# Attention kernel with pre-norm: token transposes moved to another PSUM bank, side steps laid anew, and separate signals for the q and k stacks

## The diff under test

- The `ht` transposes leave `STEPS` and `ps_side`. They go into `ps_heads`, the bank of the value product, in slots 29 and 30 of phase 0 and slots 5 and 6 of phase 1, once VectorE has read the bank. The later turns of the inverse row sums wait for ScalarE's copies of them.
- The remaining eight side steps of a phase get new slots. The output projection of unit 2 moves to the start of the next phase 0. The last batch has a table of its own. The slots of the layer-norm statistics and of ScalarE's b copies are new.
- `stacked` is split: q and k copies signal apart. The high part of step 2 (q) waits only for q copies of step 0, that of step 3 (k) for k copies of step 1.
- In the first stack, ScalarE issues the eight k copies of heads 0 and 1 ahead of its first exponential; SyncE issues 5 q copies in all and the k copies of heads 2 and 3 instead of all k copies.
- SyncE and GpSimd programs are unrolled over the batches instead of looping.

```diff
-STEPS = (
-    (("qk", 0, (1, 1, 2, 2)), ("o", 3, (5, 6, 7, 7)), ("qk", 1, (9, 9, 10, 10)), ("qk", 2, (12, 13, 14, 15)),
-     ("qk", 3, (17, 17, 18, 18)), ("v", 0, (20, 20, 21, 21)), ("v", 1, (23, 23, 25, 25)),
-     ("ht", 0, (27, 27, 27, 27)), ("ht", 1, (28, 28, 28, 28)), ("ht", 2, (29, 29, 29, 29)),
-     ("ht", 3, (30, 30, 30, 30))),
-    (("qk", 0, (1, 1, 2, 2)), ("v", 0, (4, 4, 5, 5)), ("qk", 1, (6, 6, 7, 7)), ("v", 1, (9, 9, 10, 10)),
-     ("o", 0, (13, 14, 15, 15)), ("qk", 2, (17, 17, 18, 18)), ("qk", 3, (20, 21, 22, 22)),
-     ("o", 1, (25, 25, 26, 26)), ("o", 2, (29, 29, 30, 30))),
+    (("o", 2, (1, 2, 3, 3)), ("qk", 0, (4, 4, 5, 5)), ("o", 3, (7, 7, 7, 8)), ("qk", 1, (9, 10, 12, 12)),
+     ("qk", 2, (14, 14, 15, 15)), ("qk", 3, (16, 17, 18, 18)), ("v", 0, (20, 21, 21, 21)),
+     ("v", 1, (22, 22, 25, 26))),
+    (("qk", 0, (0, 1, 1, 2)), ("v", 0, (4, 4, 5, 5)), ("qk", 1, (6, 6, 6, 7)), ("qk", 2, (8, 9, 9, 10)),
+     ("o", 0, (13, 13, 13, 14)), ("qk", 3, (16, 17, 17, 18)), ("v", 1, (20, 21, 23, 26)),
+     ("o", 1, (28, 28, 29, 30))),
+LAST_STEPS = (("o", 0, (13, 13, 14, 14)), ("o", 1, (21, 21, 22, 22)), ("o", 2, (29, 29, 30, 30)))
+
+HT_ROWS = {(0, 29): 0, (0, 30): 1, (1, 5): 2, (1, 6): 3}
+HT_UNITS = {(0, 3): 2, (1, 0): 4}
...
-STATS = {i: t for t, i in enumerate((10, 12, 13, 15, 18, 20, 21, 23))}
+STATS = {i: t for t, i in enumerate((3, 7, 8, 10, 20, 22, 23, 24))}
...
+        def stack_count(n, g, h, fills, steps_more=0):
+
+            count = (fills * CHUNKS + steps_more) * STEP_DMAS
+            if g == 0:
+                first = PARTS - POOL_COPIES if n == "q" else 0 if h < ACT_HEADS else PARTS
+                count += first - CHUNKS * STEP_DMAS
+            return count * 16
...
             sp.wait_ge(lo_done, QK_STEPS - 1)
-            for h in range(PARTS):
-                stack_start(sp, stacked[0][h], h, "q", range(POOL_COPIES, PARTS))
+            stack_start(sp, stacked["q"][0][0], 0, "q", range(POOL_COPIES, PARTS))
             sp.wait_ge(lo_done, QK_STEPS)
-            for h in range(PARTS):
-                stack_start(sp, stacked[0][h], h, "k", range(PARTS))
+            for h in range(1, PARTS):
+                stack_start(sp, stacked["q"][0][h], h, "q", range(POOL_COPIES, PARTS))
+                if h >= ACT_HEADS:
+                    stack_start(sp, stacked["k"][0][h], h, "k", range(PARTS))
...
+            act.wait_ge(lo_done, QK_STEPS)
+            for h in range(ACT_HEADS):
+                stack_start(act, act_stacked[h], h, "k", range(PARTS))
             for m in range(EXP_AHEAD):
                 exp(m, m)
...
                     for h in range(PARTS):
-                        if s == 0:
-                            act.wait_ge(stacked[g][h], stack_count(g, b + 1))
-                        elif s == 2:
-                            act.wait_ge(stacked[ng][h], stack_count(ng, nb, 2))
+                        if s < 2:
+                            act.wait_ge(stacked[n][g][h], stack_count(n, g, h, b + 1))
+                        else:
+                            act.wait_ge(stacked[n][ng][h], stack_count(n, ng, h, nb, 1))
                     high_part(nb, ng, s, hi[s % 2][:])
...
+                if (g, i) in HT_ROWS and not last:
+                    s = HT_ROWS[g, i]
+                    pe.wait_ge(normed, (b + 1) * TILES + (s // DCH + 1) * PARTS)
+
+                    pe.wait_ge(heads_normed, unit(b, g, u))
+                    pe.wait_ge(ht_done, (b + 1) * HT_STEPS + s)
+                    for t in range(PIECES):
+                        turn_ht(s, t)
```

More of the change, by code:

```diff
@@ L56 @@
 STEPS = (
[7 rows of a table removed]
-)
+    (("o", 2, (1, 2, 3, 3)), ("qk", 0, (4, 4, 5, 5)), ("o", 3, (7, 7, 7, 8)), ("qk", 1, (9, 10, 12, 12)),
[4 more added lines that the diff above has]
+     ("o", 1, (28, 28, 29, 30))),
+)
+LAST_STEPS = (("o", 0, (13, 13, 14, 14)), ("o", 1, (21, 21, 22, 22)), ("o", 2, (29, 29, 30, 30)))
+HT_ROWS = {(0, 29): 0, (0, 30): 1, (1, 5): 2, (1, 6): 3}
+HT_UNITS = {(0, 3): 2, (1, 0): 4}
 START_STEPS = (("ht", 0), ("ht", 1), ("qk", 0), ("ht", 2), ("ht", 3), ("qk", 1), ("qk", 2), ("qk", 3),
                ("v", 0), ("v", 1))
-STATS = {i: t for t, i in enumerate((10, 12, 13, 15, 18, 20, 21, 23))}
-ACT_COPIES = {(g, at[-1] + 1) for g in range(PHASES) for kind, _, at in STEPS[g] if kind != "ht"} | {(0, i) for i in STATS}
+STATS = {i: t for t, i in enumerate((3, 7, 8, 10, 20, 22, 23, 24))}
+ACT_COPIES = (
+    (6, 8, 10, 11, 13, 16, 19, 20, 23, 24, 26, 27),
+    (0, 1, 4, 9, 11, 13, 15, 18, 22, 26, 27, 28, 31),
+)
 def steps(g, first, last):
-    return [(kind, s, at) for kind, s, at in STEPS[g]
-            if not (first and g == 0 and kind == "o")
-            and not (last and (kind == "ht" or g == 1 and kind in ("qk", "v")))]
+    if last and g == 1:
+        return LAST_STEPS
+    return [(kind, s, at) for kind, s, at in STEPS[g] if not (first and g == 0 and kind == "o")]
 def side_work(g, i, first, last):
@@ L165, in gnn_kernel @@
         LN_STEPS = 7
+        POOL_COPIES, ACT_HEADS = 3, 2
+        STEP_DMAS = PARTS
         qk_weights_in = sem("qk_weights_in")
@@ L171, in gnn_kernel @@
         res_in = [sem(f"res_in{i}") for i in range(2)]
-        stacked = [[sem(f"stacked{g}_{h}") for h in range(PARTS)] for g in range(PHASES)]
-        start_stacked = [sem(f"start_stacked{h}") for h in range(PARTS)]
+        stacked = {n: [[sem(f"{n}_stacked{g}_{h}") for h in range(PARTS)] for g in range(PHASES)] for n in "qk"}
+        pool_stacked = [sem(f"pool_stacked{h}") for h in range(PARTS)]
+        act_stacked = [sem(f"act_stacked{h}") for h in range(ACT_HEADS)]
         out_stored = sem("out_stored")
@@ L225, in next_phase, with out_count @@
             return (b, 1) if g == 0 else (b + 1, 0)
-        def held(eng, count):
-            return count if isinstance(count, int) else eng.snap(eng.to_reg(count))
+        def out_count(b, g, s):
+            return b * UNITS + (s + 1 - UNITS if g == 0 else s + 1)
         def slots(slot):
@@ L264, in stack_step @@
                                   parts[r][h * HEAD_DIM:(h + 1) * HEAD_DIM, :].bitcast(F32)
-                                  ).then_inc(stacked[g][h], 16)
+                                  ).then_inc(stacked[n][g][h], 16)
         block = ctx.enter_context(nc.Block())
@@ L276, in load_res, with store @@
                              ).then_inc(res_in[u % 2], 16)
[L278 to L282, removed]
             def stack(bg, g, s):
-                wait(lo_done, qk_step(bg, g, s) + 1)
+                sp.wait_ge(lo_done, qk_step(bg, g, s) + 1)
                 stack_step(sp, g, s)
-            def store(b, u, more):
-                wait(out_ready, b * UNITS + (u + 1))
+            def store(b, u):
+                sp.wait_ge(out_ready, b * UNITS + (u + 1))
                 sp.dma_start(out_v[b, :, u * UNIT_TILES:(u + 1) * UNIT_TILES, :], res[:, u % 2]
                              ).then_inc(out_stored, 16)
-                if more:
-                    wait(out_stored, (b * UNITS + (u + 1)) * 16)
-                    load_res(*((b, u + 2) if u + 2 < UNITS else (b + 1, u + 2 - UNITS)))
+                nb, nu = (b, u + 2) if u + 2 < UNITS else (b + 1, u + 2 - UNITS)
+                if nb < BATCH:
+                    sp.wait_ge(out_stored, (b * UNITS + (u + 1)) * 16)
+                    load_res(nb, nu)
             def load_weights(n, src, done):
@@ L325, in _ @@
             sp.wait_ge(ht_turned, HT_STEPS)
             load_x(1)
[L328 to L358, removed]
+            for b in range(BATCH):
+                for g in range(PHASES):
+                    nb, ng = next_phase(b, g)
+                    sp.wait_ge(scores_done, row(b, g, 0) + 1)
+                    for kind, s, _ in steps(g, b == 0, b == BATCH - 1):
+                        if kind == "qk":
+                            stack(nb, ng, s)
+                            if g == 1 and s == 1 and b + 2 < BATCH:
+                                sp.wait_ge(ht_turned, (b + 2) * HT_STEPS)
+                                load_x(b + 2)
+                        elif kind == "o":
+                            store(*((b - 1, s) if g == 0 else (b, s)))
@@ L359, in _ @@
+            store(BATCH - 1, UNITS - 1)
             sp.wait_ge(out_stored, BATCH * UNITS * 16)
@@ L367, in _ @@
             pool.memset(ln["power"][:], -0.5).then_inc(ln_chain, 1)
-            def own():
-                pool.wait_ge(ident_ready, 1)
             def deviations(base, tiles, moments_count):
-                count = held(pool, moments_count)
-                own()
-                pool.wait_ge(moments_done, count)
+                pool.wait_ge(moments_done, moments_count)
                 mean, var = mean_var[:, tiles, 0], mean_var[:, tiles, 1]
@@ L388, in deviations @@
                 pool.tensor_tensor(t2, t1, var_eps, ALU.mult).then_inc(ln_chain, 1)
-                count = held(pool, base + 5)
-                own()
-                pool.wait_ge(ln_chain, count)
```

(85 more changed lines are left out.)

## What the kernel has to compute

```
h = relu(layernorm(x))                                  # x: 8 x 1024 x 256
q, k, v = h @ Wq + bq, h @ Wk + bk, h @ Wv + bv         # 8 heads of 32
scores = q @ k.T / sqrt(32) + (1 - adj) * -1e9          # adj: 1024 x 1024
out = softmax(scores) @ v
return x + out @ Wo + bo
```

## The kernel as it stood

| what | value |
|---|---|
| time, median of 3 | 1222.38 us (1217.54 to 1224.61) |
| the profiled execution | 1217.43 us, span 1215.5 us |
| PE (TensorE) busy | 1152.9 us, 95% |
| ACT (ScalarE) busy | 1026.3 us, 84% |
| DVE (VectorE) busy | 958.9 us, 79% |
| POOL (GpSimd) busy | 131.5 us, 11% |
| granted TensorE clock, mean | 0.99 of full speed |

### One profiled run, no edit

One profiled execution on the slowest core, in us unless ns is written; L12 is line 12 of the kernel. 1 busy time (PEld: TensorE's weight loads), 2 busy tenths in 40 slices (PEclk: granted clock), 3 DMA queues, 4 the chain that ended last, 5 costly groups with the idle time before them and its releaser, 6 DMA issues.

```text
span 1215.5 us, 28626 instructions
## 1 busy us (share of the span) xinstructions
PE 1152.9 (95%) x10756; PEld 881.5 (73%) x10756; DVE 958.9 (79%) x1739; ACT 1026.3 (84%) x1891; POOL 131.5 (11%) x234
## 2 busy tenths in 40 slices
PE   5699999999999999999999999999999999999997
PEld 4467777777777777777776777767777677777665
DVE  4778788788887788877887888878788788886885
ACT  2589888898888888898888988889888898889885
POOL 3102001020011101030011200002001020010001
PEclk9799999999999999999999999999999999999999
DMA  8523223322323223332233232333223312333001
GB/s 265 159 70 84 68 75 95 78 72 71 96 80 88 68 73 96 80 87 71 69 90 88 70 86 73 93 83 88 70 71 96 79 36 71 88 88 85 21 19 36
DMA packets 76591, 99.47 MB, mean 82 GB/s; under 512 B 17969, under 2 KB 43697, under 8 KB 76465
## 3 DMA queue, kind: packets, MB, share of 16 engines
q1 hardware_dynamic: 75888, 96.15, 29.8%
q0 software_dynamic: 576, 1.57, 0.5%
HBM read 22.15 MB, written 8.39 MB: 25 GB/s over the span
## 4 chain that ended last, share of the span: by engine, by line
PE 75%; ACT 9%; SPq 7%; DVE 4%; DMA 2%; issue 2%; POOL 0%; ACTq 0%; DVEq 0%; POOLq 0%
PE ps_turn L688 24%; PE ps_scores L674 17%; PE ps_heads L748 17%; PE ps_side L695 7%; SPq L263 6%; PE ps_side L704 4%; PE ps_side L722 4%; ACT rows L459 4%; ACT turned_a L465 3%; DMA k_stack<-k_lo 2%; ACT ht L481 1%; SPq L255 1%; DVE rows L535 1%; DVE turned_b L542 1%; DVE heads_t L578 1%
## 5 line engine op out<-in xcount | busy, mean ns | idle before, releaser
L535 DVE CUSTOM_DVE_ANT_0 rows<-ps_scores,mask 128x1024 f32<-128x1024 f32 x512 | 622.2, 1215 | 30.3 <-PE ps_scores L674 18.8
L459 ACT ACTIVATE rows<-rows,row_min 128x1024 f32<-128x1024 f32 x512 | 591.4, 1155 | 15.4 <-DVE row_min L535 15.4
L688 PE MATMUL ps_turn<-ident_r,rows_raw 128*128 128x128 f32 x4096 | 476.7, 259 | 33.0 <-ACT turned_a L465 25.8
L688 PEld LDWEIGHTS ps_turn<-ident_r,rows_raw 128*128 128x128 f32 x4096 | 397.8, 141 | 136.0 <-issue 73.0
L465 ACT ACTIVATE turned_a<-ps_turn 128x512 f32<-128x512 f32 x512 | 306.6, 599 | 86.8 <-PE ps_turn L688 85.4
L674 PE MATMUL ps_scores<-k_stack,q_stack 128*128 128x512 f32 x1024 | 361.2, 434 | 10.5 <-DMA k_stack<-start_k_lo 10.5
L542 DVE COPY turned_b<-ps_turn 128x512 f32<-128x512 f32 x320 | 220.3, 688 | 130.3 <-PE ps_turn L688 130.3
L674 PEld LDWEIGHTS ps_scores<-k_stack,q_stack 128*128 128x128 f32 x1024 | 154.1, 190 | 13.0 <-issue 8.3
L426 POOL COPY inv_wide<-row_inv 128x256 f32<-128x256 f32 x64 | 25.5, 399 | 1020.4 <-DVE row_inv L572 965.2
L748 PE MATMUL ps_heads<-turned_a,v 128*32 128x256 f32 x2048 | 123.8, 382 | 1.0 <-ACT inv_wide L485 1.0
L748 PE MATMUL ps_heads<-turned_b,v 128*32 128x256 f32 x2048 | 123.8, 382 | 0.0
(11 more groups left out here) (59 smaller groups left out, 559.6 us busy)
## 6 DMA issues: line engine op xcount, KB each, us to landing
q_stack<-q_hi SPq DMA_DIRECT2D x240, 64.0 KB, 2.0
q_stack<-q_lo SPq DMA_DIRECT2D x240, 64.0 KB, 2.0
k_stack<-k_hi SPq DMA_DIRECT2D x240, 64.0 KB, 2.0
k_stack<-k_lo SPq DMA_DIRECT2D x240, 64.0 KB, 2.0
res<-in_x SPq DMA_DIRECT2D x32, 256.0 KB, 2.7
out<-res SPq DMA_DIRECT2D x32, 256.0 KB, 2.2
xn<-in_x SPq DMA_DIRECT2D x7, 1024.0 KB, 5.4
mask<-in_adj SPq DMA_DIRECT2D x1, 3584.0 KB, 14.6
```

The costliest lines, as they stand in the source:

```text
L459: nc.scalar.activation(rows[:, m % RING, :], rows[:, m % RING, :], ACT.Exp, bias=row_min[:, m % RING:m % RING + 1], scale=-1.0, accum_out= ...
L535: nc.vector.tensor_tensor_reduce(out=rows[:, m % RING, :], in0=ps_scores[m % 2][:], in1=mask[:, qt, :], scale=1.0, scalar=START_MIN, op0=A ...
L688: tr = nc.tensor.transpose(ps_turn[half][:, k, :].bitcast(F32R), rows_raw[:, i % RING, kt * P:(kt + 1) * P], ident_r[:])
```

## Timing with the edit

Faster: a run takes 2.9% less time than it did.

The kernel takes 1185.37 us after the change (median, 1184.45 to 1186.36), against 1219.96 us before (1217.46 to 1224.61) on the same chip: a ratio of 0.9712, with a 95% interval from 0.9676 to 0.9749. In the experiments' runs the kernel before had medians of 1217.4 and 1217.8 us, so some 2 us of the 34.6 are its own spread. That spread goes with TensorE's granted clock: beside the experiments the kernel before took 1215.4 us in the execution with a mean granted clock of 0.993 and 1221.4 and 1222.4 us in the two with 0.986, while every execution of the kernel after has 0.993. The profiled executions have spans of 1215.5 and 1184.2 us, 31.3 us apart.

The account below looks back on a forecast made before the run. The prediction took TensorE, busy 95% of the span, to bound the kernel. Its terms summed to 1222.4 - 18 - 2 - 2 = 1200 us, with a range from 1190 to 1213 us.

Parts of the forecast that it names:

- The shared signal gives 18 us: High part of q, second half of tokens: without its wait for k copies, 20 us saved, less some 2 us.
- The k write six slots after its copies would find them landed or nearly so: High part of k: written six slots after its copies began, against five for the old wait, it should hardly wait.
- The gain can only come out of TensorE's idle time: Whole kernel: TensorE is busy 95% of the span with unchanged work, so only its idle time can shrink.
- Token transposes in pairs give 2 us: End of phase 0: four token transposes in a row cost TensorE 0.59 us; pairs shrink this, 2 us for seven batches.
- Three issuers bring the start 2 to 3 us forward: Start: TensorE waits for k copies issued by one queue; shared among three issuers, work starts 2 to 3 us earlier.

## Afterwards

### Why the prediction was wrong in size and right in direction

The kernel went from 1219.96 to 1185.37 us, 34.6 us less, where 1200 us had been forecast, from 1222.4, with 1190 as the low end. The main cause of the gain is the one that had been named. One semaphore counted the copies of q and of k together, so ScalarE held back the high part of q, and with it the transposes' copies that TensorE needs, until k copies had landed. Giving the two their own signals, with nothing else changed, took the kernel from 1217.4 to 1197.1 us: 20.3 us.

- *The shared signal gives 18 us (8 waits of 2.5 us, less 2).* Right in mechanism; that the size came near owes something to luck. TensorE's eight stops were 1.33 to 2.66 us long, 16.6 us together and not 20. By an estimate of each slot's own work, the slots that they stand in lost 17.9 us, and 0.7 us with the signals apart, so hardly anything had to be taken off. The rest had not been counted: in the profiled execution the granted clock fell twice from 2.4 to 1.2 GHz for 3.4 us just after this wait, and with the wait gone it did not. With the signals joined again in the new kernel it took 1308.8 us, so nothing hides the wait.
- *The k write six slots after its copies would find them landed or nearly so.* Right: ScalarE stood 5.5 us in six times for it, and TensorE's longest wait for ScalarE to copy transposes out was 0.6 us.
- *The gain can only come out of TensorE's idle time.* This is the step that failed, and with it the sum left the new slots out. Idle time fell by 18.2 us and busy time by 13.1 us, with the same 10,756 matmuls. Matmuls overlap in their records, so a hold-up of a few tenths of a us between two slots counts as busy: with no idle time noted, two slots took 2.0 and 2.1 us for the work of one that took 1.52 us. Of the 13.1 us, 4.7 went with the signals apart, the two stretches at half clock among it, and 6.2 with the new slots. From the first transposes of the exponentials to the last, 511 slots with the same work, TensorE took 1159.6 us before and 1128.0 us after, which is the whole change of the span. The Trainium skill (Perfetto Trace Analysis, Identifying the Most-Contended Engine) warns that matmul busy share is no good measure of how close a kernel is to roofline, because matmuls are pipelined. This case agrees: TensorE was 95% busy before, and yet 13.1 us of the gain came out of its busy time.
- *The new slots of the side work.* No term of the sum had them, by that same step. With every old slot put back the new kernel takes 1192.2 us and with the new ones 1184.2 us (both with SyncE issuing the first k copies): 8.0 us, of which 5.4 us are gone if only the rule for who copies the b halves is put back. The two traces are 7.3 us apart, 6.2 us in busy time and 1.1 us in idle time. Four pieces of the output projection and their slots took 6.07 us spread one, one, two with VectorE doing every copy, and 5.45 us as three, one, none with ScalarE taking two of the copies.
- *Token transposes in pairs give 2 us.* The mechanism held and the term was too small: 3.4 us, added to signals apart (1197.1 to 1193.7 us). It had been sized by the 0.59 us of idle time in one place; by the estimate of each slot's own work, the slots around it lost 2.04 us a batch before and 1.67 us with the pairs, and the second phase of a batch 1.65 and 1.51 us.
- *Three issuers bring the start 2 to 3 us forward.* No gain, and in the traces the other sign. With SyncE issuing all first k copies again the new kernel took 1184.2 us, 1.1 us less than with ScalarE's help, with ranges that touch; its first transposes came at 42.60 us against 44.53 us. The median from issue to landing of the k copies of the low part was 6.5 us from ScalarE and 4.8 us from SyncE, against 3.3 us from SyncE with no third issuer. The Trainium skill (DMA: Bandwidth & Descriptors, Issuing engines are not separate DMA queues) says that copies of all issuers run on the same 16 DMA engines and that more issuers save only the time to initiate them. The trace agrees in that the copies of every issuer took longer to land beside a third, GpSimd's first q copies 5.7 us against 4.7, and here not even the time to issue was saved at the first transposes.
- *Loops unrolled on SyncE and GpSimd.* Not in the sum. Two kernels that differ in this and in small points of order took 1193.7 and 1192.2 us, and what sets their traces apart lies at the start: TensorE's first work came at 10.6 us instead of 12.0, while from one batch to the next both take 143.3 us. Not named among the changes, VectorE's wait for the second half of the first tokens, ahead of each mean and variance, went as well; it held the first of them up by 1.1 us. That wait was not taken out by itself, so it is the likely cause and not a shown one. Taken together, the first transposes went from 44.17 to 42.60 us without the loops and this wait, and back to 44.53 us with the third issuer.

Together: 20.3 + 3.4 + 1.5 + 8.0 - 1.1 = 32.1 us, which is 1217.4 less 1185.4, as each step starts from the kernel that the last one ended with. The other 2 to 3 us of the 34.6 are the spread of the kernel before from one set of runs to the next, and that spread goes with its granted clock: 1215.4 us at a mean of 0.993, 1222.4 us at 0.986. The largest part of what the forecast lacked is the slots.

### What to carry to other kernels

Give each buffer's reuse the narrowest signal that makes it safe: a count shared with copies issued later turns into a wait for those. On TensorE, measure a step of a regular pipeline from start to start, not by idle time, since hold-ups under a few tenths of a us are recorded as busy; then balance each step against what the copying engines need in that same step. Before you spread first copies over more issuers, look at how long each takes from issue to landing while others are in flight.

### What the runs showed that I had not expected

- In the profiled execution before the change, stops of TensorE of 2.39 and 2.50 us were followed by 3.4 us at half clock, and six others of 1.33 to 2.66 us were not. With the signals joined again in the new kernel there were fifteen stops of 5.5 to 7.0 us, and the granted clock fell at every one, for 6.8 us (10.2 at one); its mean was 0.95 against 0.99. The Trainium skill (TensorE: Matmul & The Clock Gate, Part 1) ties the clock to how busy TensorE has been; the rows agree in that it fell only in a stop or right behind one.
- The new layout of slots gains 8 us with separate signals; with q's high part waiting for the k copies again the new kernel takes 1308.8 us, 91 us more than the kernel before.
- Issuing 128 KB copies from three engines instead of two raised the median time from issue to landing of the k copies of the low part from 3.3 us to 4.8 and 6.5 us.
- In the kernel before, VectorE waited ahead of its first mean and variance for tokens that it did not yet need. In all five kernels without that wait TensorE's first work came at 10.6 us, in all three with it at 12.0 us.
